# Two heads as two row tiles of 64 rows in the score matmuls of a mixture of attention experts

## What was changed

Each head gets a half of the array: rows 0 to 63 for the even head of a pair, 64 to 127 for the odd one. In each half the first row carries the bar of the absent classes, 48 rows the three products, and the last row the shift; `qs` no longer holds zeros for the other head and has half its size. A matmul of `maxima` or `shifted_scores` contracts over one half (63 or 64 rows) at tile position (0, 0) or (64, 0), even heads into bank 0 of `pS`, odd heads into bank 1. `maxima` of a sequence now waits for both reductions of the sequence before. The four shifted matmuls of 140 columns become eight of 70. The transfers into `ks` and of the shift row are split in two, the bar is written twice, and heads are reordered where `pt` and `mx` are read or written.

```diff
-BAR = 2 * TERM
-SHIFT = 127
-KS = SHIFT + 1
+HALF = 64
+SHIFT = HALF - 1
+KS = 2 * HALF
...
-        qs = sb("qs", [KS, 2, H, UC], F16)
+        qs = sb("qs", [KS, 2, H // 2, UC], F16)
...
-                    sp.dma_start(ks[0:BAR, par, :, :], kd[par].rearrange("g a t d n -> (a t d) g n")).then_inc(s_stack[par], 16)
+                    for a in range(2):
+                        sp.dma_start(ks[a * HALF + 1:a * HALF + 1 + TERM, par, :, :], kd[par, :, a].rearrange("g t d n -> (t d) g n"))\
+                            .then_inc(s_stack[par], 16)
...
-                    sp.dma_start(qs[SHIFT:SHIFT + 1, par, :, hf * HC:(hf + 1) * HC],
-                                 shiftd[par, hf].rearrange("(h b) t -> h (b t)", h=H)[None]).then_inc(s_shift[hf], 16)
+                    for a in range(2):
+                        sp.dma_start(qs[a * HALF + SHIFT:a * HALF + SHIFT + 1, par, :, hf * HC:(hf + 1) * HC],
+                                     shiftd[par, hf].rearrange("(g a b) t -> a g (b t)", a=2, b=UB // 2)[a:a + 1]).then_inc(s_shift[hf], 16)
...
             def maxima(c, e, b):
...
-                for hf in range(2):
-                    if b:
-                        pe.wait_ge(half_max_ready, c.by(128) + e * 16 + 2 * b + hf - 1)
-                    for i in range(4):
-                        h = 4 * hf + i
-                        last = mm(pS[0:NT, hf, i * NT:(i + 1) * NT], qs[0:SHIFT, e % 2, h, tokens(b)], ks[0:SHIFT, e % 2, h // 2, tokens(b)],
-                                  start=True, stop=True)
-                    last.then_inc(half_scores_done, 1)
+                else:
+                    pe.wait_ge(half_max_ready, c.by(128) + e * 16 + 2 * b)
+                for p in range(H // 2):
+                    for a in range(2):
+                        s = a * HALF
+                        last = mm(pS[0:NT, a, p * NT:(p + 1) * NT], qs[s:s + SHIFT, e % 2, p, tokens(b)], ks[s:s + SHIFT, e % 2, p, tokens(b)],
+                                  start=True, stop=True, tile_position=(s, 0))
+                        if p == H // 2 - 1:
+                            last.then_inc(half_scores_done, 1)
...
             def shifted_scores(c, e, b):
...
                 for p in range(H // 2):
-                    o = pS[0:NT, p // 2, (p % 2) * 2 * NT:(p % 2 + 1) * 2 * NT].rearrange("p (h t) -> p h t", h=2)
-                    last = mm(o, ks[0:KS, e % 2, p, tokens(b)], qs[0:KS, e % 2, 2 * p:2 * p + 2, tokens(b)], start=True, stop=True)
+                    for a in range(2):
+                        s = a * HALF
+                        last = mm(pS[0:NT, a, p * NT:(p + 1) * NT], ks[s:s + HALF, e % 2, p, tokens(b)], qs[s:s + HALF, e % 2, p, tokens(b)],
+                                  start=True, stop=True, tile_position=(s, 0))
                 last.then_inc(shifted_done, 1)
...
             def half_maxima(c, e, b):
                 for hf in range(2):
                     dve.wait_ge(half_scores_done, c.by(128) + e * 16 + 2 * b + hf + 1)
-                    V.tensor_reduce(mx[:, b // 4, 4 * hf:4 * hf + 4, b % 4], pS[0:NT, hf, 0:HC].rearrange("p (h t) -> p h t", h=4), AX, ALU.max)\
+                    V.tensor_reduce(mx[:, b // 4, hf:H:2, b % 4], pS[0:NT, hf, 0:HC].rearrange("p (h t) -> p h t", h=4), AX, ALU.max)\
                         .then_inc(half_max_ready, 1)
```

More of the change, by code:

```diff
@@ L150, in build @@
         xr = sb("xr", [128, UC])
-        bars = sb("bars", [BAR + 1, UB, NCLS], F16)
+        bars = sb("bars", [128, UB, NCLS], F16)
         qh16 = sb("qh16", [128, 2, UC], F16)
         kh16 = sb("kh16", [128, 2, UC], F16)
-        qs = sb("qs", [KS, 2, H, UC], F16)
+        qs = sb("qs", [KS, 2, H // 2, UC], F16)
         ks = sb("ks", [KS, 2, H // 2, UC], F16)
@@ L388, in stack @@
                     sp.wait_ge(s_kd, written)
-                    sp.dma_start(ks[0:BAR, par, :, :], kd[par].rearrange("g a t d n -> (a t d) g n")).then_inc(s_stack[par], 16)
+                    for a in range(2):
+                        sp.dma_start(ks[a * HALF + 1:a * HALF + 1 + TERM, par, :, :], kd[par, :, a].rearrange("g t d n -> (t d) g n"))\
+                            .then_inc(s_stack[par], 16)
                     sp.wait_ge(s_qd, written)
                     for a in range(2):
-                        sp.dma_start(qs[a * TERM:(a + 1) * TERM, par, a:H:2, :], qd[par, :, a].rearrange("g t d n -> (t d) g n"))\
+                        sp.dma_start(qs[a * HALF + 1:a * HALF + 1 + TERM, par, :, :], qd[par, :, a].rearrange("g t d n -> (t d) g n"))\
                             .then_inc(s_stack[par], 16)
@@ L540, in maxima @@
                 if b == 0:
-                    pe.wait_ge(s_stack[e % 2], c.by(192) + (e // 2 + 1) * 48)
+                    pe.wait_ge(s_stack[e % 2], c.by(256) + (e // 2 + 1) * 64)
                     if e % E < 2:
@@ L568, in shifted_scores @@
                 if b % 4 == 0:
-                    pe.wait_ge(s_shift[b // 4], c.by(128) + (e + 1) * 16)
+                    pe.wait_ge(s_shift[b // 4], c.by(256) + (e + 1) * 32)
                 for p in range(H // 2):
-                    o = pS[0:NT, p // 2, (p % 2) * 2 * NT:(p % 2 + 1) * 2 * NT].rearrange("p (h t) -> p h t", h=2)
-                    last = mm(o, ks[0:KS, e % 2, p, tokens(b)], qs[0:KS, e % 2, 2 * p:2 * p + 2, tokens(b)], start=True, stop=True)
+                    for a in range(2):
+                        s = a * HALF
+                        last = mm(pS[0:NT, a, p * NT:(p + 1) * NT], ks[s:s + HALF, e % 2, p, tokens(b)], qs[s:s + HALF, e % 2, p, tokens(b)],
+                                  start=True, stop=True, tile_position=(s, 0))
                 last.then_inc(shifted_done, 1)
@@ L583, in weigh_values @@
                     s, at = 32 * (h % 4), h // 4 * NT
-                    w = pt[:, b % 2, h * NT:(h + 1) * NT]
+                    i = h % 2 * (H // 2) + h // 2
+                    w = pt[:, b % 2, i * NT:(i + 1) * NT]
                     last = mm(pC[s:s + 32, at:at + NT], vtok[e % 2][:, b * H + h, :], w, start=True, stop=True, tile_position=(0, s))
@@ L739, in landmarks @@
                             mm(pL[0:NT, b:b + 1], onehot[:, b, 0:NT], ones16[:, 0:1], start=True, stop=True)
-                        last = mm(pL[BAR:BAR + 32, 64:64 + UB * NCLS], ones16[:, 0:32], onehot[:, :, T0:NT], start=True, stop=True,
-                                  tile_position=(0, BAR))
+                        last = mm(pL[:, 64:64 + UB * NCLS], ones16[:, :], onehot[:, :, T0:NT], start=True, stop=True)
                         last.then_inc(class_counts_done, 1)
@@ L1346, in _ @@
             V.memset(gall[:, :, 0:6], 4.0).then_inc(s_dve, 1)
-            V.memset(qs[0:BAR, :, :, :], 0.0).then_inc(s_dve, 1)
-            V.memset(qs[BAR:KS, :, :, :], ROWK).then_inc(s_dve, 1)
+            V.memset(qs[:, :, :, :], 0.0).then_inc(s_dve, 1)
+            for a in range(2):
+                V.memset(ks[a * HALF:a * HALF + 32, :, :, :], 0.0).then_inc(s_dve, 1)
+                V.memset(ks[a * HALF + 32:a * HALF + HALF, :, :, :], ROWK).then_inc(s_dve, 1)
             V.memset(pt[64:128, :, :], 0.0).then_inc(s_dve, 1)
             V.memset(probs_t[64:128, :], 0.0).then_inc(s_dve, 1)
-            V.memset(ks[BAR:KS, :, :, :], ROWK).then_inc(s_dve, 1)
             V.tensor_copy(text_f[:, :], text_i[:, :]).then_inc(s_dve, 1)
@@ L1354, in _ @@
             V.tensor_scalar(hA[:, :, T0:NT], bc(sc("txtw")[:, None, :], 1, UB), sc("txtb"), None, ALU.add).then_inc(s_dve, 1)
-            dve.wait_ge(s_dve, 22)
-            V.tensor_scalar(ks[BAR:KS, :, :, :], ks[BAR:KS, :, :, :], cc("I")[BAR:KS, SHIFT:SHIFT + 1], None, ALU.mult).then_inc(s_dve, 1)
-            dve.wait_ge(s_dve, 23)
+            dve.wait_ge(s_dve, 24)
+            for a in range(2):
+                s = a * HALF
+                V.memset(qs[s:s + 1, :, :, :], ROWK).then_inc(s_dve, 1)
+                V.tensor_scalar(ks[s + 32:s + HALF, :, :, :], ks[s + 32:s + HALF, :, :, :], cc("I")[s + 32:s + HALF, s + SHIFT:s + SHIFT + 1],
+                                None, ALU.mult).then_inc(s_dve, 1)
+            dve.wait_ge(s_dve, 28)
             dve.sem_inc(s_init, 1)
@@ L1536, in bar @@
             def bar(c, par, w):
-                row = ks[BAR:BAR + 1, par, :, :].rearrange("p g (b t) -> p g b t", b=UB)[:, :, :, T0:NT]
-                V.tensor_copy(row, bars[BAR:BAR + 1, None, :, :].broadcast_to((1, H // 2, UB, NCLS))).then_inc(barred_ready, 1)
+                for a in range(2):
+                    s = a * HALF
+                    row = ks[s:s + 1, par, :, :].rearrange("p g (b t) -> p g b t", b=UB)[:, :, :, T0:NT]
+                    last = V.tensor_copy(row, bars[s:s + 1, None, :, :].broadcast_to((1, H // 2, UB, NCLS)))
+                last.then_inc(barred_ready, 1)
             def landmarks(c, e, t):
@@ L1583, in landmarks @@
                         V.tensor_scalar(lncount[:, 0, :], pL[0:NT, 0:UB], 1.0, None, ALU.max)
```

(2 more changed lines are left out.)

## The program it belongs to

```python
def _expert(x, Wqkv, bqkv, Wo, bo, g1, be1, W1, bf1, W2, bf2, g2, be2):
    qkv = x @ Wqkv.T + bqkv
    q, k, v = (to_heads(t) for t in jnp.split(qkv, 3, axis=-1))
    attn = jax.nn.softmax(jnp.einsum('bhqd,bhkd->bhqk', q * scale, k), axis=-1)
    ctx = jnp.einsum('bhqk,bhkd->bhqd', attn, v)...
    x = _layernorm(x + ctx @ Wo.T + bo, g1, be1)
    h = gelu(gelu(x @ W1.T + bf1) @ W2.T + bf2)
    return _layernorm(x + h, g2, be2)
...
return jnp.einsum('ebsd,bse->bsd', eo, gated)
```

## Baseline

| | us |
|---|---|
| time, median of 3 (lowest to highest) | 2546.75 (2542.88 to 2546.98) |
| profiled execution, its own time | 2549.05 |
| span of its profile | 2547.2 |
| busy PE (matmul) | 2241.9 (88%) |
| busy PEld (weight loads, which overlap PE) | 1697.7 (67%) |
| busy DVE (VectorE) | 1528.5 (60%) |
| busy ACT (ScalarE) | 1438.9 (56%) |
| busy POOL (GpSimd) | 378.5 (15%) |

### One profiled run, no edit

One profiled execution on the slowest core, in us unless ns is written; L12 is line 12 of the kernel. 1 busy time (PEld: TensorE's weight loads), 2 busy tenths in 40 slices (PEclk: granted clock), 3 DMA queues, 4 the chain that ended last, 5 costly groups with the idle time before them and its releaser, 6 DMA issues.

```text
span 2547.2 us, 62125 instructions
## 1 busy us (share of the span) xinstructions
PE 2241.9 (88%) x23744; PEld 1697.7 (67%) x23744; DVE 1528.5 (60%) x4075; ACT 1438.9 (56%) x2457; POOL 378.5 (15%) x332
## 2 busy tenths in 40 slices
PE   2757899999999899999999899999999999989986
PEld 2635666776667676777667766776667666666664
DVE  4143577556765577566775577656775567666552
ACT  0031476556665566556665566655675467666664
POOL 0020022011210122001220122101220112110101
PEclk9857999999999999999999999999999999999997
DMA  3302533445434533445345444444445334344441
GB/s 99 96 1 69 144 116 115 127 126 147 122 120 140 146 106 117 135 132 153 107 124 149 126 117 123 137 136 137 118 124 144 102 108 128 115 125 138 146 133 53
DMA packets 196043, 305.50 MB, mean 120 GB/s; under 512 B 19992, under 2 KB 139864, under 8 KB 195400
## 3 DMA queue, kind: packets, MB, share of 16 engines
q1 hardware_dynamic: 195768, 301.64, 40.4%
HBM read 202.78 MB, written 98.79 MB: 118 GB/s over the span
## 4 chain that ended last, share of the span: by engine, by line
PE 66%; ACT 12%; DVE 11%; issue 6%; DMA 2%; SPq 1%; DVEq 0%; POOL 0%; ACTq 0%; POOLq 0%
PE pB L631 10%; PE pA L627 8%; PE pA L500 7%; PE pB L500 7%; PE pS L550 7%; PE pL L647 6%; PE pC L585 4%; ACT pt L1026 4%; PE pA L505 3%; PE pS L572 3%; PE pL L673 3%; ACT r L1026 2%; DVE mx L1393 1%; DVE lms L1464 1%; ACT lms L1026 1%
## 5 line engine op out<-in xcount | busy, mean ns | idle before, releaser
L1393 DVE TENSOR_REDUCE mx<-pS 70x4 f32<-70x280 f32 x1024 | 410.1, 440 | 170.0 <-PE pS L550 166.4
L1026 ACT ACTIVATE g<-pA,bf1c 128x280 f32<-128x280 f32 x512 | 246.2, 493 | 417.9 <-PE pA L627 417.1
L1026 ACT ACTIVATE pt<-pS,lncount 70x560 f32<-70x560 f32 x512 | 369.3, 721 | 179.7 <-PE pS L572 176.9
L631 PE MATMUL pB<-g,effn 128*128 128x280 f32 x1024 | 352.1, 435 | 5.4 <-ACT g L1026 3.2
L1405 DVE COPY cxd<-pC 128x140 f32<-128x140 f32 x512 | 154.0, 301 | 285.7 <-PE pC L585 281.8
L627 PE MATMUL pA<-y,effn 128*128 128x280 f32 x1024 | 319.7, 404 | 1.4 <-DVE y L1425 1.1
L550 PEld LDWEIGHTS pS<-ks,qs 127*70 127x70 f16 x4096 | 211.1, 115 | 126.1 <-DVE mx L1393 53.9
L550 PE MATMUL pS<-ks,qs 127*70 127x70 f16 x4096 | 255.4, 202 | 44.5 <-DVE mx L1393 31.0
L572 PE MATMUL pS<-qs,ks 128*70 128x140 f16 x2048 | 214.2, 226 | 41.1 <-ACT pt L1026 37.9
L572 PEld LDWEIGHTS pS<-qs,ks 128*70 128x70 f16 x2048 | 160.9, 112 | 125.7 <-ACT pt L1026 62.9
L585 PE MATMUL pC<-pt,vtok 128*32 128x70 f32 x8192 | 231.9, 231 | 6.0 <-issue 2.0
(11 more groups left out here) (196 smaller groups left out, 3789.5 us busy)
## 6 DMA issues: line engine op xcount, KB each, us to landing
patches<-x_in SPq DMA_DIRECT2D x48, 784.0 KB, 6.9
sumsd<-cxd SPq DMA_DIRECT2D x64, 560.0 KB, 3.0
effn<-effn_in SPq DMA_DIRECT2D x64, 514.0 KB, 3.7
kd<-kh SPq DMA_DIRECT2D x192, 140.0 KB
qd<-qh SPq DMA_DIRECT2D x192, 140.0 KB
ks<-kd SPq DMA_DIRECT2D x64, 420.0 KB, 4.3
qs<-qd SPq DMA_DIRECT2D x128, 210.0 KB, 3.4
cx<-sumsd SPq DMA_DIRECT2D x64, 280.0 KB
```

The source lines that it names most:

```text
L631: last = mm(pB[:, hf, 0:HC], ef(f, "w2", k * D, (k + 1) * D), halves(g[:, k, :])[:, hf], start=(k == 0), stop=(k == FCH - 1), skip_group_c ...
L1026: return nc.scalar.activation(out_, in_, f, **kw)
L1393: V.tensor_reduce(mx[:, b // 4, 4 * hf:4 * hf + 4, b % 4], pS[0:NT, hf, 0:HC].rearrange("p (h t) -> p h t", h=4), AX, ALU.max)\
```

## A guess before measuring

TensorE was taken to bound the kernel where the change acts. Maxima +70 us, shifted scores about nothing, setup and transfers small, some loss absorbed by existing waits: +58 us, 2605 us, 8 times in 10 between 2505 and 2670 us.

## On the chip

Change in run time: +2.5%.

The kernel after takes 2607.86 us (median of 4, 2601.79 to 2622.88) against 2546.86 us before (median of 4): 61 us or 2.5% longer, ratio 1.0251 with a 95% interval of 1.0206 to 1.0296. The forecast was 2605 us.

What follows compares the result with a forecast made beforehand.

Steps and rivals of the forecast that it cites:

- the maxima would pay 0.14 us 512 times for the change of the array's shape, 70 us: Maxima score matmuls: leaving full array shape and returning costs 0.27 us, side-by-side row tiles save 0.13; +70 us over 512 times.
- the 0.27 us taken from the column tiles: Price of leaving the full array shape and coming back, read from the trace around the column tiles of L585 and L716.
- Shifted scores: one more change of shape eats the saving: Shifted scores mostly stand before column tiles already, so they pay one more change: 0.12 - 0.13 us, about nothing.
- Both banks before the next scores: hardly any slack: Both reductions, 0.44 us each behind about 0.35 us of matmul, nearly fill a 1.30 us round; VectorE returns a cheap switch's gain.
- The rounds of 1.30 us: Maxima before the change: from one group of eight score matmuls to the next takes 1.30 us, TensorE streaming throughout.
- Setup and transfers are small: The changed setup and the additional transfers were taken to cost little; no size in us was given.

## Looking back

### Why the time was right and the sum was not

The forecast was 2605 us from +58 us; 2607.86 us from +61 us was measured. The sign and the size came out, but by luck: the sum's largest term, 70 us, was some six times too large, and waits to which it gave no price made up for that.

**The main cause.** The greater part of the 61 us (2.5%) is not the row tiles but the new order of the work, in which TensorE waits longer for others. With the whole of that order, the split transfers and eight shifted matmuls, but every matmul on the whole array and the setup of before, the kernel took 2587.9 us beside 2551.2 us before, 1.46% or 37 us longer. The largest part of this that was measured alone is a wait: when the first scores of a sequence had to wait for both reductions of the sequence before, and nothing else was changed, the kernel took 2568.5 us beside the same 2551.2 us, 0.70% or 18 us longer. Of the other 19 us some 11 probably belong to the split transfers; the order of the two banks and the split of the shifted matmuls cost 5 and 3 us, both within the noise. Row tiles for the maxima alone, on top of the 37 us, cost some 11 us, row tiles for the shifted scores alone nothing that the intervals show, and the first scores start 7 us later: together some 55 of the 61 us, if the terms may be added, which no run shows.

In the traces the wait and the rest fall into different places. From the first scores on, the first seven units took 28 us more after than before (2047.6 us and 2019.9 us), and with the wait alone they already took 21 us more (2040.7 us). The last unit took 308.1 us after and 285.6 us before, and with the wait alone 285.1 us; of its 22 us the wait alone makes nothing.

**The step that failed: the maxima would pay 0.14 us 512 times for the change of the array's shape, 70 us.** Going over to row tiles for the maxima alone, with all else as in the run on the whole array, cost 0.43%, 11 us. The mechanism exists, and its size in a round was close: 0.22 us out and back against the 0.27 us taken from the column tiles, 0.13 us saved, and a round of 1.40 us instead of 1.30 us. What failed is the multiplication by 512, as if TensorE set the pace of every round. In 28 of the 64 experts VectorE also has landmark work, and TensorE waits there for its reductions (from one group of landmark scores to the next 5.38 us before and 5.49 us after). Summed over these experts, the rounds of the maxima became 8 us shorter when the maxima went to row tiles (426.6 us instead of 434.8 us); in the 36 others they became 17 us longer (407.9 us instead of 390.7 us). Nor may the price and the wait be added: with the whole array a round without landmark work is VectorE's, 1.32 us, and with row tiles it is TensorE's, 1.40 us; only the longer of the two counts.

**Shifted scores: one more change of shape eats the saving.** Right in the time: with the shifted scores alone as row tiles it was 2588.4 us, against 2587.9 us with every matmul on the whole array.

**Both banks before the next scores: hardly any slack.** Seen, but given no price: it stood only as what would take back a gain. Alone it cost 18 us, and TensorE's waits for the reductions rose from 31 us to 75 us; after the whole change they are 80 us. The rounds of 1.30 us, of which the prediction spoke, took 1.30 to 1.32 us in the median with the wait alone; most of its cost in the rounds, 10 of 15 us, lay in the experts with landmark work. The Trainium skill, "TensorEngine Tiling (Array Packing)", section "PSUM Bottleneck", warns that tiling speeds up the matmuls but not the reading of their results. This kernel agrees: the matmuls of the scores lost 132 us of busy time, the reductions stayed at 410 us, and the span grew.

**Setup and transfers are small.** Mis-sized. VectorE's memsets moved the first scores from 241.7 to 248.9 us, 7 us. The run with the wait, the split transfers and the banks in turn took 0.44%, 11 us, more than the one with the wait alone, and in its trace all of it lies in the last unit (296.0 us instead of 285.1 us), where TensorE's waits for transfers into `qs` doubled. The split transfers are the likelier cause of this, but they were not run by themselves.

**What the sum did not have: the clock.** In the last unit, which has no more patches to embed, TensorE runs out of work when the transfers or the reductions are late, and the granted clock falls to its lower level of 1.2 GHz for some microseconds. TensorE's timeline of the kernel after, then a row of busy times as above, with a granted clock of 0.50, half of full speed:

```profile
2328.80 0.33 PE L553 MATMUL pS<-ks,qs 63*70 63x70 f16 x8 [2.26 <-DMA qs<-qd]
...
2330.01 0.45 PE L553 MATMUL pS<-ks,qs 63*70 63x70 f16 x8 [0.70 <-DVE mx L1404]
...
2331.49 1.14 PE L634 MATMUL pA<-y,effn 128*128 128x280 f32 x2
...
2336.41 0.64 PE L634 MATMUL pA<-y,effn 128*128 128x280 f32 x2
```

```profile
2330.00:2336.00 6.00, 5.99 (x33) 3.79 (x34) 2.85 (x8) 0.99 (x2) 1.30 (x1) 0.50 0.37 117
```

After a wait of 2.26 us for a transfer and one of 0.70 us for a reduction, the same two matmuls (L634) take 1.14 us instead of 0.64 us until the clock is back at 2.4 GHz. In the last unit the mean granted clock is 0.91 after and 0.95 before, over the whole execution 0.962 and 0.967. The part of the clock can be estimated: 2547.2 times 0.967 is 2463 us before, 2604.6 times 0.962 is 2506 us after, so some 42 of the 57 us between the two profiled spans would be there at full clock, and some 15 us are its fall, if TensorE set the pace wherever the clock was low. These 15 us lie inside the terms above, not beside them.

What stays open is how the 2.5% divide to the last part: the terms overlap, the intervals are 0.2 to 0.5% wide on either side, and neither the split transfers nor the setup was run alone.

### What to carry to other kernels

A saving on one engine counts only in the rounds that this engine paces: before multiplying a price by the number of rounds, sort the rounds by what ends last in each. When two matmul groups are paired into two banks, the reader of the banks loses its head start; price that new wait as a term of its own: here it cost 18 us, and the pairing gained nothing to set against it. A tile shape that differs from its neighbours' pays to go in and out, here 0.22 us where eight paired matmuls save 0.13 us; pairing is worth trying where the groups are longer or the neighbours have the same shape, which no run here tried.

### What was not expected of the hardware

In the kernel after, span times mean granted clock was nearly the same in every execution: spans of 2604.6, 2621.1, 2600.0 and 2607.5 us went with clocks of 0.962, 0.956, 0.963 and 0.961, and the products lie between 2504 and 2506 us. So the 21 us between the shortest and the longest execution go with the clock. It does not hold everywhere: with every matmul on the whole array, spans of 2583.9 to 2587.4 us gave products from 2493 to 2499 us. The product tells how much of a difference goes with the clock; it is no better measure of the time.

Two row tiles of 64 rows ran fully side by side: on average 0.017 us from matmul to matmul instead of 0.034 us, weight loads included, at 70 columns. A memset of one partition took as long, 3.79 us for 4480 values, as one of 32 partitions of the same length.
